# An adaptive FFN kernel on one Trainium2 core: the order of TensorE's first product, and small work moved from VectorE to GpSimd and ScalarE

## The chip, the cores and the metric

The kernel runs on one core of one Trainium2 chip. The core has five engines with their own instruction streams, which wait for one another by semaphores: TensorE (PE in the rows, PEld for its weight loads), VectorE (DVE), ScalarE (ACT), GpSimd (POOL) and SyncE (SP), which here issues most of the DMA transfers. A "q" behind an engine's name marks an instruction that its sequencer handles, such as the issue of a transfer. The metric is the device time of one execution, in microseconds (us).

## The reference

x has 128 samples of 32 channels by 256 values. Each sample picks one of 200 weight matrices (32 by 32) by its condition and mixes its channels with it. The result goes through two quantized linear layers with a GELU between them (256 to 1024 to 256), and is added to x.

```python
    return jnp.einsum('bct,bcd->bdt', x, w)
...
    def _act_quant(x):
        scale = 127.0 / jnp.clip(jnp.max(jnp.abs(x), axis=-1, keepdims=True), EPS)
        return jnp.clip(jnp.round(x * scale), -128.0, 127.0) / scale

    def _weight_quant(w):
        scale = 1.0 / jnp.clip(jnp.mean(jnp.abs(w)), EPS)
        return jnp.clip(jnp.round(w * scale), -1.0, 1.0) / scale
...
    h = _bitlinear(x, w1)
    h = jax.nn.gelu(h)
    return _bitlinear(h, w2)
x = x + _L0_ffn_ref(_L0_cond_ref(x, itok_B_1_198, L0_cond_weights), L0_ffn_w1, L0_ffn_w2)
```

`_bitlinear` is the product of the two quantized operands. The maxima run over one row (one channel of one sample), the means over a whole weight matrix. Nothing can be rounded before the maximum of its row, or the mean of its matrix, is known.

## The kernel before

The 4096 rows of x are 32 tiles of 128 rows (four samples each). Tiles go in pairs for the first part and in quads (four tiles) for the loops. Per tile s, with k = s mod 4 for the buffers:

- *mix_pair* (TensorE, L365): y of a pair of tiles, x times a block diagonal matrix `mix` of the chosen weights. `mix[0]` and `mix[1]` hold a quad each.
- *pair_max, pair_step, pair_h_scale, pair_inv* (VectorE, L572 to L585): the row maxima of y, the step y_step, the factor h_scale for the GELU, and y_inv for the rounding.
- *round_pair* (ScalarE, L799): y times y_inv, rounded by adding a large constant, into y_mag. *turn_pair* (TensorE, L347) transposes y_mag, *copy_pair* (VectorE, L591) copies it into y_t.
- *up* (TensorE, L388): the first layer into h_ps, which has two buffers. *gelu* (ScalarE, L808): scaled by h_scale, into g. It waits for up, for h_scale and for the rounding of the tile four before.
- *tile_max, tile_rec* (VectorE, L596, L605): maximum of g and its reciprocal. *guard_tile, o_scale_tile, round_tile* (GpSimd, L304, L300, L308): g_inv, the output's factor o_scale, and g rounded to g_int.
- *turn* (TensorE, L405): g_int transposed into gt_ps, one buffer. *copy_turned* (ScalarE, L815) copies it into g_t. *down* (TensorE, L426): the second layer. *result* (VectorE, L613): times o_scale, plus x; SyncE stores pairs of tiles.

The order on each engine is written by hand. In TensorE's loop a step is: up of tile s, down of tile s-4, on even tiles the turn and the mix of later pairs, turn of tile s-2. On VectorE, `stage1_step` does an even tile and with it the pair work of two pairs ahead; `step` does an odd tile. The last quad stands outside the loops, and the last tile is split in halves so that VectorE and GpSimd round one half each (L783, L329).

Before the loops both weight matrices are loaded, their mean magnitudes taken (ScalarE and VectorE one part each), the weights rounded, clipped to -1, 0 or 1, transposed by TensorE and copied. For w2, GpSimd rounds both halves (L289), VectorE clips them (L650, into w2_tern), TensorE turns them (L525), VectorE and ScalarE copy one half each into w2_t (L756, L873). For the first two quads GpSimd gathers the weight rows tile by tile, and VectorE's *spread* (L645) multiplies a pair's rows with own_block into the diagonal blocks. For the other quads, GpSimd gathers whole samples (L281), which go to a DRAM tensor and come back as blocks, SyncE's *load_mix*. The gather's row numbers come from the conditions, clamped by VectorE (*clamp_conditions*).

SyncE loads w1 in two halves, x of tiles 0 and 1, w2 in four quarters (each behind the landing of an earlier load), x of tiles 2 and 3 and then x by quads (L188). The load of a quad waits until the x before it has landed. At the end it stores tiles 28 and 29 together (L238), behind two additions on GpSimd (L335), then tiles 30 and 31 one by one (L241).

Of the kernel before, what the change touches and what calls it, by code (L numbers as in the profile page):

```python
# [23 lines left out]
def adaln_ffn(nc: bass.Bass, x: bass.AP, cond: bass.AP, cond_w: bass.AP,  # L24
# [19 lines left out]
    with ExitStack() as ctx:  # L44
# [76 lines left out]
        mix_ready = sem("mix_ready")  # L121
# [15 lines left out]
        unit_ready, act_step = sem("unit_ready"), sem("act_step")  # L137
        w1_t_ps, w2_clipped, w2_t_ps = sem("w1_t_ps"), sem("w2_clipped"), sem("w2_t_ps")
# [3 lines left out]
        w1_ready, w2_ready = sem("w1_ready"), sem("w2_ready")  # L142
        dve_step = sem("dve_step")
# [35 lines left out]
        def _(sp):  # L179
# [23 lines left out]
            sp.dma_start(w1_tiles[:, half:HK, :], w1_rows[:, half:HK, :]).then_inc(w1_in_b, 16)  # L203
            load_x(0, 2).then_inc(x_first, 16)
# [32 lines left out]
            sp.wait_ge(sum_added, 2)  # L237
            sp.dma_start(out_rows[:, TILES - 4:TILES - 2, :], x_tiles[:, TILES - 4:TILES - 2, :]).then_inc(stored, 16)  # L238
# [7 lines left out]
        def _(pool):  # L246
# [39 lines left out]

            pool.wait_ge(w2_scale_ready, 1)
# [51 lines left out]
        def _(pe):  # L339
# [12 lines left out]
            def mix_pair(quad, parity, n):  # L352
# [3 lines left out]
                if isinstance(quad, int) and quad <= 1:  # L356
                    pe.wait_ge(mix_ready, pair)
# [85 lines left out]
            def step(i, k, stage1_n=None, parity=0):  # L443
                s = QUAD * i + k
                up(s, k, 2 * i + k // 2)
# [3 lines left out]
                turn(s - 2, (k - 2) % RING)  # L449

# [66 lines left out]
            up(2, 2, 1)  # L517

# [42 lines left out]
        def _(dve):  # L561
# [109 lines left out]
            def stage1_step(i, k, pair, n):  # L671
# [9 lines left out]
                pair_h_scale(1 - n)  # L681
# [4 lines left out]
            for place, value in ((sample_sel, 1.0), (ident_w, 1.0), (own_block, 1.0), (ident, 1.0)):  # L686
# [9 lines left out]
            dve.wait_ge(cond_col_in, 16)  # L696
            clamp_conditions(cond_col[:, :], cond_col_i[:, :], cond_col_wrap[:, :],
                             cond_col_f[:, :]).then_inc(cond_col_ready, 1)
# [6 lines left out]
                                    apply_absolute_value=True).then_inc(w1_part_dve, 1)  # L705
            dve.wait_ge(w1_sum_ps, 1)
# [31 lines left out]
            pair_inv(1, 1)
            dve.wait_ge(w2_sum_ps, 1)
            weight_scale(o_ps[:, 0:2], w2_mean, w2_scale, w2_scale_ready)  # L740
            spread(2)
# [177 lines left out]
```

## Time and profile before

| | |
|---|---|
| median of 3 runs | 110.56 us (110.48 to 112.3) |
| profiled execution | 110.12 us, its span 108.3 us |
| TensorE busy | 92.5 us, 85% of the span (weight loads 64.4 us) |
| VectorE busy | 88.8 us, 82% |
| ScalarE busy | 83.6 us, 77% |
| GpSimd busy | 67.2 us, 62% |
| granted TensorE clock | 0.995 over the span, the upper level (2.4 GHz) |
| chain that ended last | TensorE 31%, VectorE 25%, ScalarE 16%, issue 14%, DMA 5%, GpSimd 4% |

The span runs from the first to the last instruction; the execution's time holds a little more around it. Busy times are unions of the instructions' spans, and neighbours on one engine overlap, so an operation is priced below by the distance from its start to the start of the next one where that is what the engine pays. In a timeline row, the bracket is the idle time of the engine just ahead, and what ended it. Spans on GpSimd are rough.

### The profile page before, as it was taken

To read this page: it belongs to the slowest core of one execution; us is meant where nothing else is said; L and a number is where in the kernel's file an instruction comes from. 1 tells how busy PE (TensorE), PEld (TensorE's weight loads), DVE (VectorE), ACT (ScalarE), POOL (GpSimd) and SP (SyncE) were. 2 spreads that over 40 slices of the span, in tenths; PEclk is the share of its full clock that TensorE was granted. 3 is DMA by queue.
4 is the path that set the end of the run, shared out by engine and by line. 5 is a ranking of instruction groups with operands and counts; after the bars stand their busy time and mean duration, and the time that the engine had idled before them with its cause. 6 is when DMAs were issued, how large, how long until landed. Compare 5 with 4: busy or idle time off the path is not lost.

```text
span 108.3 us, 2523 instructions
## 1 busy us (share of the span) xinstructions
PE 92.5 (85%) x681; PEld 64.4 (60%) x681; DVE 88.8 (82%) x218; ACT 83.6 (77%) x109; POOL 67.2 (62%) x122
## 2 busy tenths in 40 slices
PE   0769596695999998999899989998999895999870
PEld 0347463362767675767576757675767574677650
DVE  3286989989698979897989798979897989799850
ACT  3224576587798998889888988898889888899930
POOL 6476766883837484748474847484748474857860
PEclk9999999999999999999999999999999999999998
DMA  2897488752005340634062407340202020203025
GB/s 33 260 306 248 158 256 338 212 191 42 0 0 178 116 121 6 163 128 115 9 185 106 115 6 176 115 115 6 97 0 97 0 97 0 97 3 103 0 97 194
DMA packets 14427, 12.15 MB, mean 112 GB/s; under 512 B 4308, under 2 KB 13652, under 8 KB 14420
## 3 DMA queue, kind: packets, MB, share of 16 engines
q1 hardware_dynamic: 13840, 11.41, 34.0%
q0 software_dynamic: 400, 0.66, 2.1%
q8 instruction: 3, 0.05, 0.2%
q14 instruction: 4, 0.03, 0.1%
q10 hardware_dynamic: 180, 0.00, 0.1%
HBM read 7.34 MB, written 4.72 MB: 111 GB/s over the span
## 4 chain that ended last, share of the span: by engine, by line
PE 31%; DVE 25%; ACT 16%; issue 14%; DMA 5%; POOL 4%; ACTq 0%; SPq 0%; DVEq 0%; POOLq 0%
PE h_ps L388 10%; PE o_ps L426 10%; ACT g L808 8%; DVE y_max L572 6%; ACT g_t L815 6%; DMA w_in<-in_w 5%; DVE g_max L596 5%; PE y_ps L365 4%; DVE y_t L591 4%; ACT y_mag L799 2%; POOL g_int L308 2%; PE gt_ps L405 2%; DVE x_all L613 2%; DVE y_step L577 1%; PE yt_ps L347 1%
## 5 line engine op out<-in xcount | busy, mean ns | idle before, releaser
L596 DVE TENSOR_REDUCE g_max<-g 128x1 f32<-128x1024 f32 x31 | 37.6, 1213 | 3.7 <-ACT g L808 3.6
L308 POOL TENSOR_SCALAR g_int<-g,g_inv 128x1024 int8<-128x1024 f32 x31 | 34.6, 1117 | 2.8
L808 ACT ACTIVATE g<-h_ps,h_scale 128x1024 f32<-128x1024 f32 x31 | 34.6, 1116 | 2.2 <-PE h_ps L388 2.1
L815 ACT ACTIVATE g_t<-gt_ps 128x1024 bf16<-128x1024 int8 x30 | 30.7, 1023 | 3.9 <-PE gt_ps L405 3.9
L388 PE MATMUL h_ps<-w_t,y_t 128*128 128x512 bf16 x124 | 31.9, 379 | 1.4 <-DVE w_t L650 1.1
L426 PE MATMUL o_ps<-w_t,g_t 128*128 128x256 bf16 x224 | 29.1, 273 | 1.7 <-DVE x_all L613 1.6
L426 PEld LDWEIGHTS o_ps<-w_t,g_t 128*128 128x128 bf16 x224 | 21.1, 98 | 12.8 <-issue 4.3
L304 POOL TENSOR_SCALAR g_inv<-g_rec 128x1 f32<-128x1 f32 x31 | 6.9, 222 | 24.7 <-DVE g_rec L605 24.2
L613 DVE SCALAR_TENSOR_TENSOR x_all<-o_ps,o_scale,x_all 128x256 f32 (+1 forms) x28 | 13.5, 483 | 4.7 <-PE o_ps L426 1.8
L799 ACT ACTIVATE y_mag<-y_ps,y_inv 128x256 f32<-128x256 f32 x30 | 12.6, 470 | 5.4 <-DVE y_inv L582 5.4
L388 PEld LDWEIGHTS h_ps<-w_t,y_t 128*128 128x128 bf16 x124 | 10.7, 98 | 9.5 <-DVE w_t L650 1.3
L365 PE MATMUL y_ps<-x_all,mix 128*128 (+1 forms) x60 | 16.3, 394 | 0.0
L405 PE MATMUL gt_ps<-ident,g_int 128*128 128x128 f16 x120 | 11.6, 219 | 1.2 <-ACT g_t L815 1.2
L300 POOL TENSOR_SCALAR o_scale<-g_max,w_unit 128x1 f32<-128x1 f32 x32 | 10.1, 314 | 3.3
L405 PEld LDWEIGHTS gt_ps<-ident,g_int 128*128 128x128 f16 x120 | 9.1, 98 | 3.6 <-issue 1.3
L365 PEld LDWEIGHTS y_ps<-x_all,mix 128*128 128x128 f32 x60 | 10.2, 190 | 0.9
L572 DVE TENSOR_REDUCE y_max<-y_ps 128x2 f32<-128x512 f32 x15 | 10.2, 681 | 0.4 <-PE y_ps L365 0.4
L271 POOL DMA_INDIRECT mix_rows<-in_cond_w,row_of x8 | 7.8, 974 | 3.5 <-issue 2.1
L347 PE MATMUL yt_ps<-ident,y_mag 128*128 128x128 f16 x60 | 5.8, 220 | 2.3 <-ACT y_mag L799 2.3
L347 PEld LDWEIGHTS yt_ps<-ident,y_mag 128*128 128x128 f16 x60 | 4.4, 98 | 3.5 <-ACT y_mag L799 3.0
L591 DVE TENSOR_SCALAR y_t<-yt_ps 128x512 bf16<-128x512 f16 x15 | 6.2, 415 | 0.0
L605 DVE RECIPROCAL g_rec<-g_max 128x1 f32<-128x1 f32 x32 | 5.1, 159 | 0.6
(105 smaller groups left out, 73.1 us busy)
## 6 DMA issues: line engine op xcount, KB each, us to landing
out<-x_all SPq DMA_DIRECT2D x15, 256.0 KB, 2.2
x_all<-in_x SPq DMA_DIRECT2D x7, 512.0 KB, 3.6
w_in<-in_w SPq DMA_DIRECT2D x2, 512.0 KB, 4.9
w_in<-in_w SPq DMA_DIRECT2D x4, 256.0 KB, 3.5
x_all<-in_x SPq DMA_DIRECT2D x2, 256.0 KB, 5.1
mix_dram<-mix_samples SPq DMA_DIRECT2D x1, 512.0 KB, 2.7
mix<-mix_dram SPq DMA_DIRECT2D x24, 16.0 KB, 1.7
out<-x_all SPq DMA_DIRECT2D x2, 128.0 KB, 2.0
```

Of the source, the lines that this page charges most:

```text
L308: nc.gpsimd.tensor_scalar(g_int[:, k, :], g[:, k, :], g_inv[:, k:k + 1], 1.0, ALU.mult, ALU.mult).then_inc(g_int_ready, 1)
L347: ins = nc.tensor.transpose(yt_ps[:, (e * DK + c) * P:(e * DK + c + 1) * P], halves(y_mag[:, n, e * D + c * P:e * D + (c + 1) * P]), ident ...
L365: ins = nc.tensor.matmul(y_ps[:, e * D:(e + 1) * D], diag[:, k * P:(k + 1) * P], x_all[:, bass.ds((2 * pair + e) * D, D)], start=True, sto ...
L388: ins = nc.tensor.matmul(h_ps[k % 2][:, n * HALF:(n + 1) * HALF], y_t[:, k // 2, (k % 2) * D + c * P:(k % 2) * D + (c + 1) * P], w1_t[:, c ...
L405: ins = nc.tensor.transpose(turned[:, c * P:(c + 1) * P], pairs[:, c * P:(c + 1) * P], ident[:, :])
L426: ins = nc.tensor.matmul(sums[:, 0:D], every_other(g_t[:, k, :], c // 2, c % 2), w2_t[:, c, :], start=(c == 0), stop=(c == HK - 1))
L572: nc.vector.tensor_reduce(y_max[:, 2 * n:2 * n + 2], y_ps[:, :].rearrange("p (e t) -> p e t", e=2), AX.X, ALU.max, apply_absolute_value=Tr ...
L596: nc.vector.tensor_reduce(g_max[:, k:k + 1], g[:, k, :], AX.X, ALU.max, apply_absolute_value=True).then_inc(g_max_done, 1)
L613: nc.vector.scalar_tensor_tensor(row, sums[:, 0:D], o_scale_of(s, k), row, ALU.mult, ALU.add).then_inc(result_ready, 1)
L799: ins = nc.scalar.activation(y_mag[:, n, e * D:(e + 1) * D], y_ps[:, e * D:(e + 1) * D], ACT.Copy, scale=y_inv[:, 2 * n + e:2 * n + e + 1] ...
L808: nc.scalar.activation(g[:, k, :], h_ps[k % 2][:, :], ACT.Gelu_apprx_tanh, scale=h_scale[:, k:k + 1]).then_inc(g_ready, 1)
L815: nc.scalar.activation(g_t[:, k, :], turned[:, 0:H // 2].bitcast(I8), ACT.Copy).then_inc(g_t_ready, 1)
```

## The change

What it does, by engine:

- TensorE: in a step, up of tile s+1 stands at the foot instead of up of tile s at the head. In the start, up of tile 3 stands ahead of the turns of w2, and up of tile 4 between the turns of g of tiles 0 and 1. The first turn of g waits for VectorE's half of w2_t alone, the loop for ScalarE's half.
- GpSimd: does the spreads of pairs 2 and 3, only the first half of w2's rounding, and from tile 4 on the h_scale of a pair, behind the guard of an even tile. o_scale comes behind the rounding.
- VectorE: loses those spreads and, in the loop, h_scale. The steps of w2's scale are set between those of pair 1. The first clip of w2 comes ahead of the maximum of pair 2. The second clamp of the conditions comes behind the sums of w1.
- ScalarE: rounds the second half of w2, between the GELUs of tiles 1 and 2, and issues the store of tiles 28 and 29.
- SyncE: waits for the first half of w1 ahead of the load of x of tiles 0 and 1.

```diff
             sp.dma_start(w1_tiles[:, half:HK, :], w1_rows[:, half:HK, :]).then_inc(w1_in_b, 16)
+            sp.wait_ge(w1_in_a, 16)
             load_x(0, 2).then_inc(x_first, 16)
...
-            sp.wait_ge(sum_added, 2)
-            sp.dma_start(out_rows[:, TILES - 4:TILES - 2, :], x_tiles[:, TILES - 4:TILES - 2, :]).then_inc(stored, 16)
...
+            pool.wait_ge(own_block_ready, 1)
+            spread(2)
             pool.wait_ge(w2_scale_ready, 1)
-            for c in range(DK):
-                nc.gpsimd.tensor_scalar(w2_int[:, c * H:(c + 1) * H], w2_in[:, c * H:(c + 1) * H], w2_scale[:, :], 1.0,
-                                        ALU.mult, ALU.mult).then_inc(w2_rounded, 1)
+            nc.gpsimd.tensor_scalar(w2_int[:, 0:H], w2_in[:, 0:H], w2_scale[:, :], 1.0,
+                                    ALU.mult, ALU.mult).then_inc(w2_rounded, 1)
...
+            def h_scale_pair(n):
+
+                nc.gpsimd.tensor_scalar(h_scale[:, 2 * n:2 * n + 2], y_max[:, 2 * n:2 * n + 2], EPS, w1_unit[:, :],
+                                        ALU.max, ALU.mult).then_inc(h_scale_ready, 1)
...
+            with pool.Fori(1, QUADS - 1):
                 for k in range(QUAD):
                     pool.wait_ge(g_rec_done, scaled)
                     pool.reg_add(scaled, scaled, 1)
                     guard_tile(k)
-                    o_scale_tile(k)
+                    if k % 2 == 0:
+                        h_scale_pair(1 - k // 2)
                     pool.wait_ge(g_inv_ready, guarded)
                     pool.reg_add(guarded, guarded, 1)
                     round_tile(k)
+                    o_scale_tile(k)
...
                 s = QUAD * i + k
-                up(s, k, 2 * i + k // 2)
                 down(s - 4, k)
                 if stage1_n is not None:
                     stage1(i + 1, parity, stage1_n)
                 turn(s - 2, (k - 2) % RING)
+                if not isinstance(s, int) or s < TILES - 1:
+                    up(s + 1, (k + 1) % QUAD, 2 * i + (k + 1) // 2)
...
-            dve.wait_ge(cond_col_in, 16)
-            clamp_conditions(cond_col[:, :], cond_col_i[:, :], cond_col_wrap[:, :],
-                             cond_col_f[:, :]).then_inc(cond_col_ready, 1)
...
+            act.wait_ge(w2_scale_ready, 1)
+            nc.scalar.activation(w2_int[:, H:2 * H], w2_in[:, H:2 * H], ACT.Copy,
+                                 scale=w2_scale[:, :]).then_inc(w2_rounded_act, 1)
...
+            act.wait_ge(sum_added, 2)
+            nc.scalar.dma_start(out_rows[:, TILES - 4:TILES - 2, :],
+                                x_all[:, (TILES - 4) * D:(TILES - 2) * D].rearrange("p (n t) -> p n t", n=2)
+                                ).then_inc(stored, 16)
```

VectorE in the start, from the reciprocal of tile 0 to the maximum of tile 3; line numbers of the kernel before, then of the changed one. mix is the spread of pair 3, w_tern the clips, w_t the copy of w2's first half.

```order
L605 RECIPROCAL g_rec<-g_max 128x1
L572 TENSOR_REDUCE y_max<-y_ps 128x2
L577 TENSOR_SCALAR y_step<-y_max 128x2
L582 RECIPROCAL y_inv<-y_step 128x2
L650 TENSOR_SCALAR w_tern<-w_int 128x1024 x2
L596 TENSOR_REDUCE g_max<-g 128x1
L605 RECIPROCAL g_rec<-g_max 128x1
L645 TENSOR_TENSOR mix<-mix_rows,own_block 128x256
L756 COPY w_t<-gt_ps 128x1024
L596 TENSOR_REDUCE g_max<-g 128x1
L591 TENSOR_SCALAR y_t<-yt_ps 128x512
L572 TENSOR_REDUCE y_max<-y_ps 128x2
```

```order
L644 RECIPROCAL g_rec<-g_max 128x1
L689 TENSOR_SCALAR w_tern<-w_int 128x1024
L611 TENSOR_REDUCE y_max<-y_ps 128x2
L616 TENSOR_SCALAR y_step<-y_max 128x2
L621 RECIPROCAL y_inv<-y_step 128x2
L689 TENSOR_SCALAR w_tern<-w_int 128x1024
L635 TENSOR_REDUCE g_max<-g 128x1
L644 RECIPROCAL g_rec<-g_max 128x1
L799 COPY w_t<-gt_ps 128x1024
L635 TENSOR_REDUCE g_max<-g 128x1
L630 TENSOR_SCALAR y_t<-yt_ps 128x512
L644 RECIPROCAL g_rec<-g_max 128x1
```

One clip moved ahead of y_max of pair 2, the spread went, and the reciprocal of tile 2 now comes ahead of y_max of pair 3.

GpSimd behind the rounding of w2, in the changed kernel; the kernel before has g_inv, o_scale and g_int for each tile here and no mix.

```order
L301 TENSOR_SCALAR w_int<-w_in,w_scale 128x1024
L316 TENSOR_SCALAR g_inv<-g_rec 128x1
L320 TENSOR_SCALAR g_int<-g,g_inv 128x1024
L295 TENSOR_TENSOR mix<-mix_rows,own_block 128x256
L312 TENSOR_SCALAR o_scale<-g_max,w_unit 128x1
L316 TENSOR_SCALAR g_inv<-g_rec 128x1
L320 TENSOR_SCALAR g_int<-g,g_inv 128x1024
```

The spread of pair 3 stands between the rounding of tile 0 and the operations of tile 1.

TensorE in the same stretch, from the mix of pair 2 to the last turn ahead of the loop, before and changed; w_tern are the turns of w2, g_int those of g, h_ps the products up.

```order
L365 MATMUL y_ps<-x_all,mix 128x256 x2
L388 MATMUL h_ps<-w_t,y_t 128x512 x4
L525 MATMUL gt_ps<-ident,w_tern 128x128 x8
L525 MATMUL o_ps<-ident,w_tern 128x128 x8
L388 MATMUL h_ps<-w_t,y_t 128x512 x4
L347 MATMUL yt_ps<-ident,y_mag 128x128 x4
L365 MATMUL y_ps<-x_all,mix 128x256 x2
L405 MATMUL gt_ps<-ident,g_int 128x128 x8
```

```order
L400 MATMUL y_ps<-x_all,mix 128x256 x2
L423 MATMUL h_ps<-w_t,y_t 128x512 x8
L563 MATMUL gt_ps<-ident,w_tern 128x128 x8
L563 MATMUL o_ps<-ident,w_tern 128x128 x8
L380 MATMUL yt_ps<-ident,y_mag 128x128 x4
L400 MATMUL y_ps<-x_all,mix 128x256 x2
L440 MATMUL gt_ps<-ident,g_int 128x128 x4
L423 MATMUL h_ps<-w_t,y_t 128x512 x4
L440 MATMUL gt_ps<-ident,g_int 128x128 x4
```

Up of tile 3 joined up of tile 2 ahead of w2's turns, and up of tile 4, which opened the loop, stands between the two turns of g.

## Rows read from the trace of the kernel before

**Rows 1.** Timeline, one round: start us, us, engine line operation out<-in shapes [idle <-releaser].

```profile
66.75 1.22 DVE L596 TENSOR_REDUCE g_max<-g 128x1 f32<-128x1024 f32 x1 [0.39 <-ACT g L808]
68.94 0.17 DVE L577 TENSOR_SCALAR y_step<-y_max 128x2 f32<-128x2 f32 x1
69.01 0.22 DVE L585 TENSOR_SCALAR h_scale<-y_max,w_unit 128x2 f32<-128x2 f32 x1
69.14 0.16 DVE L582 RECIPROCAL y_inv<-y_step 128x2 f32<-128x2 f32 x1
69.34 0.84 ACT L799 ACTIVATE y_mag<-y_ps,y_inv 128x256 f32<-128x256 f32 x2 [0.28 <-DVE y_inv L582]
69.47 0.29 POOL L300 TENSOR_SCALAR o_scale<-g_max,w_unit 128x1 f32<-128x1 f32 x1
69.86 1.12 POOL L308 TENSOR_SCALAR g_int<-g,g_inv 128x1024 int8<-128x1024 f32 x1
70.97 1.13 ACT L808 ACTIVATE g<-h_ps,h_scale 128x1024 f32<-128x1024 f32 x1
```

**Rows 2.** Timeline of the start, from the mix of pair 2 on.

```profile
17.94 1.13 PE L365 MATMUL y_ps<-x_all,mix 128*128 128x256 f32 x4
19.07 0.15 DVE L605 RECIPROCAL g_rec<-g_max 128x1 f32<-128x1 f32 x1
19.14 0.67 DVE L572 TENSOR_REDUCE y_max<-y_ps 128x2 f32<-128x512 f32 x1
19.84 0.17 DVE L577 TENSOR_SCALAR y_step<-y_max 128x2 f32<-128x2 f32 x1
20.05 0.17 DVE L582 RECIPROCAL y_inv<-y_step 128x2 f32<-128x2 f32 x1
20.13 0.74 DVE L650 TENSOR_SCALAR w_tern<-w_int 128x1024 bf16<-128x1024 int16 x2
20.16 0.79 POOL L300 TENSOR_SCALAR o_scale<-g_max,w_unit 128x1 f32<-128x1 f32 x1
20.79 1.21 DVE L596 TENSOR_REDUCE g_max<-g 128x1 f32<-128x1024 f32 x1
22.52 0.42 DVE L645 TENSOR_TENSOR mix<-mix_rows,own_block 128x256 f32<-128x256 f32 x1 [0.33 <-issue]
22.87 0.68 DVE L756 COPY w_t<-gt_ps 128x1024 bf16<-128x1024 bf16 x1
25.85 0.16 DVE L582 RECIPROCAL y_inv<-y_step 128x2 f32<-128x2 f32 x1
27.67 1.13 ACT L808 ACTIVATE g<-h_ps,h_scale 128x1024 f32<-128x1024 f32 x1
```

**Rows 3.** DMA issues from 12.8 to 13.5 us: count, KB each, us to landing.

```profile
x_all<-in_x SPq DMA_DIRECT2D x1, 512.0 KB, 4.9
```

**Rows 4.** Chain of waits, its second piece: start us, us, what.

```profile
1.29 5.74 DMA w_in<-in_w
```

**Rows 5.** Timeline of the end.

```profile
91.72 1.02 ACT L815 ACTIVATE g_t<-gt_ps 128x1024 bf16<-128x1024 int8 x1
93.18 1.11 ACT L808 ACTIVATE g<-h_ps,h_scale 128x1024 f32<-128x1024 f32 x1 [0.44 <-PE h_ps L388]
95.95 0.22 POOL L304 TENSOR_SCALAR g_inv<-g_rec 128x1 f32<-128x1 f32 x1 [1.16 <-DVE g_rec L605]
101.80 0.97 POOL L329 TENSOR_SCALAR g_int<-g,g_inv 128x512 int8<-128x512 f32 x1
104.18 0.72 POOL L335 TENSOR_TENSOR x_all<-scaled_sum,x_all 128x256 f32<-128x256 f32 x1 [0.35 <-ACT scaled_sum L828]
104.89 0.48 DVE L613 SCALAR_TENSOR_TENSOR x_all<-h_ps,o_scale,x_all 128x256 f32<-128x256 f32 x1 [0.39 <-PE h_ps L434]
104.93 0.40 SPq L238 DMA_DIRECT2D out<-x_all  x1
105.39 0.96 SPq L241 DMA_DIRECT2D out<-x_all  x2
```

More of the change, by code:

```diff
@@ L309, in round_tile @@
                                         ALU.mult, ALU.mult).then_inc(g_int_ready, 1)
-            pool.wait_ge(unit_ready, 2)
-            with pool.Fori(0, QUADS - 1):
+            def h_scale_pair(n):
+                nc.gpsimd.tensor_scalar(h_scale[:, 2 * n:2 * n + 2], y_max[:, 2 * n:2 * n + 2], EPS, w1_unit[:, :],
+                                        ALU.max, ALU.mult).then_inc(h_scale_ready, 1)
+            pool.wait_ge(g_rec_done, 1)
+            guard_tile(0)
+            pool.wait_ge(g_inv_ready, 1)
+            round_tile(0)
+            spread(3)
+            pool.wait_ge(unit_ready, 2)
+            o_scale_tile(0)
+            for k in range(1, QUAD):
+                pool.wait_ge(g_rec_done, k + 1)
+                guard_tile(k)
+                pool.wait_ge(g_inv_ready, k + 1)
+                round_tile(k)
+                o_scale_tile(k)
+            with pool.Fori(1, QUADS - 1):
                 for k in range(QUAD):
@@ L324, in _ @@
                 guard_tile(k)
+                if k == 0:
+                    h_scale_pair(1)
                 pool.wait_ge(g_inv_ready, tile)
@@ L355, in mix_pair @@
                 pe.wait_ge(x_in, 16 * quad + 16)
-                if isinstance(quad, int) and quad <= 1:
-                    pe.wait_ge(mix_ready, pair)
+                if isinstance(quad, int) and pair == 1:
+                    pe.wait_ge(mix_ready, 1)
+                elif isinstance(quad, int) and quad == 1:
+                    pe.wait_ge(mix_ready_pool, pair - 1)
                 else:
@@ L517, in _ @@
             up(2, 2, 1)
+            up(3, 3, 1)
             pe.wait_ge(w2_clipped, 2)
@@ L680, in stage1_step @@
                 pair_step(pair, n)
-                pair_h_scale(1 - n)
+                if isinstance(s, int):
+                    pair_h_scale(1 - n)
                 pair_inv(pair, n)
@@ L735, in _ @@
             pair_max(1, 1)
+            dve.wait_ge(w2_sum_ps, 1)
+            nc.vector.tensor_reduce(w2_mean[:, :], o_ps[:, 0:2], AX.X, ALU.add).then_inc(w2_mean_done, 1)
             pair_step(1, 1)
+            dve.wait_ge(w2_mean_done, 1)
+            nc.vector.tensor_scalar(w2_mean[:, :], w2_mean[:, :], EPS, None, ALU.max).then_inc(w2_mean_done, 1)
+            pair_inv(1, 1)
+            dve.wait_ge(w2_mean_done, 2)
+            nc.vector.reciprocal(w2_scale[:, :], w2_mean[:, :]).then_inc(w2_scale_ready, 1)
             pair_h_scale(1)
[L738 to L741, printed above, removed]
             tile_max(0, 0)
@@ L745, in _ @@
             tile_rec(0, 0)
+            dve.wait_ge(w2_rounded, 1)
+            clip(w2_tern[:, 0:H], w2_int[:, 0:H]).then_inc(w2_clipped, 1)
             pair_max(2, 0)
@@ L748, in _ @@
             pair_inv(2, 0)
-            for c in range(DK):
-                dve.wait_ge(w2_rounded, c + 1)
-                clip(w2_tern[:, c * H:(c + 1) * H], w2_int[:, c * H:(c + 1) * H]).then_inc(w2_clipped, 1)
+            dve.wait_ge(w2_rounded_act, 1)
+            clip(w2_tern[:, H:2 * H], w2_int[:, H:2 * H]).then_inc(w2_clipped, 1)
             tile_max(1, 1)
             tile_rec(1, 1)
-            spread(3)
             dve.wait_ge(w2_t_ps, 1)
@@ L757, in _ @@
                                   gt_ps[:, :].bitcast(BF16)).then_inc(w2_ready, 1)
-            stage1_step(0, 2, 3, 1)
+            tile_max(2, 2)
+            copy_pair(2, 0)
+            tile_rec(2, 2)
+            pair_max(3, 1)
+            pair_step(3, 1)
+            pair_h_scale(0)
+            pair_inv(3, 1)
             step(0, 3)
```

32 lines of the change are left out of this document (23 added, 9 removed).

## Prediction

> **What bounds the kernel now.** I read the page first: TensorE is busy 85% of the span, VectorE 82%, ScalarE 77%, so no engine is simply full, and what counts is which waits close into a loop. The chain of waits then shows three stretches: a start in which VectorE carries most of the steps, a long regular part, and an end. The timeline prices each of them.
>
> In the regular part one round (two tiles) is a closed loop [rows 1]. VectorE takes the maximum of an even tile's g at 66.75, turns and reduces the next pair, writes y_step at 68.94 and y_inv at 69.14. ScalarE rounds y with that at 69.34, copies a turned g, and starts the next even GELU at 70.97, which ends 1.13 later at 72.10; then the next maximum begins. So a round takes about 5.4 us, and only what stands on this loop sets its length. y_step is written in 0.17, ends at 69.11, and y_inv, which waits for it, starts at 69.14: the h_scale instruction at 69.01 sits inside that wait.
>
> In the start, ScalarE, TensorE and VectorE all wait for the x of quad 1: its load lands 4.9 us after an issue at about 13 [rows 3], which is about when TensorE mixes pair 2, at 17.94 [rows 2]. From there VectorE goes almost without a break from y_max of pair 2 (19.14) to y_inv of pair 3 (25.85), and behind that ScalarE rounds pair 3, copies, and starts the GELU of tile 4 at 27.67 [rows 2]. That GELU opens the regular part, so whatever VectorE saves between 19.14 and 25.85 comes off the kernel's time, and whatever it saves ahead of 19.14 does not, while the x load stays where it is.
>
> At the end, the GELU of tile 28 waits 0.44 for the product that feeds it [rows 5], since TensorE stands at the turn of pair 15 first. The last tile's result is ready at 104.89 + 0.48 = 105.37, but the store queue has just issued the 256 KB store at 104.93, and its last two issues take 0.96 from 105.39, about 0.48 each, so the last one goes out at about 105.87 [rows 5].
>
> **The change, part by part.** *TensorE's order in the loop.* Up of tile s+1 moves from the head of the next step to the foot of this one. Inside the loop that is the same sequence, cut at another place, so a round keeps its 5.4 us: 0. It matters only at the two ends, below.
>
> *h_scale to GpSimd.* In the loop y_inv still waits for y_step. In the start there is one place with no h_scale between the two: 19.84 to 20.05, spacing 0.21 [rows 2], against 68.94 to 69.14, spacing 0.20, with one between [rows 1]. So VectorE's part of the loop gets no shorter: 0. The cover is the other way round: h_scale now stands on GpSimd after the guard of the even tile, where o_scale stood at 69.47, the next operation 0.39 later at 69.86 [rows 1], so h_scale is written at about 69.86 and the GELU that needs it starts at 70.97. Slack 1.1 us: 0. o_scale goes behind the rounding; it is needed four tiles, two rounds, later: 0.
>
> *The start, VectorE between y_max of pair 2 and y_inv of pair 3.* Three things go. The spread of pair 3 with the idle time before it: 0.33 idle plus the spacing 22.52 to 22.87, 0.35, together 0.68 [rows 2]. One of the two clips of w2, which take 20.13 to 20.79, so 0.33 each: the first now goes ahead of y_max of pair 2. There VectorE loses the spread of pair 2, by the same spacing 0.35, so the clip fits into time in which VectorE would wait for x; without that cover it costs 0.33. Added is one reciprocal (tile 2) between the turn's copy and y_max of pair 3, 0.07 by the spacing 19.07 to 19.14 [rows 2]. Sum -0.33 - 0.68 + 0.07 = -0.94.
>
> Against it stands one new meeting. The second clip is due at 20.13. On GpSimd the reciprocal of tile 0 (19.07, about 0.35 earlier without the spread of pair 2, so 18.7) releases a guard and then the rounding, from about 19.3, which takes 1.12 [rows 1], to 20.4, and behind it now the spread of pair 3, 0.72 by the addition of the same size in [rows 5], to about 21.1. So the clip falls into a long GpSimd instruction, as no clip did before. The rows show that such neighbours exclude each other: an o_scale that takes 0.29 in the loop took 0.79 beside the clips (20.16, ending just behind them), and VectorE's own spread at 22.52 stood idle 0.33 beside GpSimd's small operations [rows 1, 2]. The cost lies between 0 (no meeting) and about 1.0 (clip held from 20.13 until 21.1). I take 0.45, near the observed 0.33, somewhat more because these GpSimd instructions are longer. The start then gives -0.94 + 0.45 = -0.49.
>
> The Trainium skill (SBUF — State Buffer, section Who interferes with whom) says that a VectorE instruction in a two-port mode and a GpSimd instruction cannot run together, and that the one that starts first keeps the ports until it is done. The o_scale row agrees for GpSimd as the second; by that rule the clip would wait for the whole rest of the rounding, or of the spread behind it, 0.3 to 1.0, and the sum below would end between 109.2 and 109.9; by the 0.33 row alone it would be 109.2.
>
> *The rest of the start.* Half of w2 is rounded by ScalarE instead of GpSimd, between the GELUs of tiles 1 and 2, where ScalarE waits for TensorE, and up of tile 4 ahead of the second turn fills a wait of TensorE for ScalarE's copy; neither is behind the VectorE steps above: 0. The wait of SyncE for the first half of w1 delays x of tiles 0 and 1; the second half of w1 landed 5.74 us after 1.29 [rows 4] with 256 KB of x beside 1024 KB of w1. Bounds: 0, or in proportion to the bytes 5.74 x 256/1280 = 1.1 sooner. The clamp of the conditions moves from ahead of the first sum of w1 into a wait. But all of this lies ahead of the x load of quad 1: 0, as long as that load lands no sooner. Queued behind the new wait are the loads of w2 and of x; if x of tiles 2 and 3 came later, the x of quad 1 would too, microsecond for microsecond.
>
> *The end.* Up of tile 28 now precedes the turn of pair 15, so its GELU starts at the end of ScalarE's copy, 91.72 + 1.02 = 92.74, or a little sooner, instead of 93.18: 0.44 or more, to some 0.65 for the guard of tile 28 on GpSimd, which waited 1.16 for VectorE at 95.95. But h_scale now stands ahead of the rounding there, 0.39. From there GpSimd's own order runs to the last half tile at 101.80, which shows no idle time before it [rows 5]. Net 0.05 to 0.3; I take 0.25. The 256 KB store goes to ScalarE's queue, so the last store no longer stands behind it: 105.87 - 105.39 = 0.48, of which I take 0.46. End: -0.71.
>
> **Sum.** -0.49 - 0.71 = -1.20. The profiled execution took 110.12 around a span of 108.3, so 108.9 in its terms; the median of the runs shown is 110.56, 0.44 above it, so 109.4 as a median.
>
> **The rivals.** *No meeting on the ports*: the clip finds GpSimd between two instructions, or the two do not disturb each other. Then the start gives 0.94 and the time is 110.56 - 0.94 - 0.71 = 108.9. For it: spans on GpSimd are rough and a few tenths decide; against it the 0.79 row.
>
> *x comes sooner.* If w1's second half lands up to 1.1 sooner and the loads behind it move with it, TensorE mixes pair 2 earlier, by perhaps 0.5, and the clip ahead of the spread: 108.9 - 0.5 = 108.4, down to 108.0. Against it: the load of quad 1 took 4.9 us for 512 KB beside the gather of the samples, and the change moves neither.
>
> *x comes later.* The load of tiles 0 and 1 is issued some 3 us later; if that shifts x of quad 1 by 0.7, the time is 110.1.
>
> *Slower than before: GpSimd's h_scale stops the GELU.* Slack is 1.1 us; if GpSimd reached h_scale more than that later (it now also carries o_scale behind each rounding), every round would grow by the excess. The regular part has 12 rounds; an excess of 0.2 gives 2.4, so 109.4 + 2.4 = 111.8. Against it: two roundings of 1.12 and five small operations of about 0.39 each [rows 1] come to some 4.2 us in a round of 5.4.
>
> **How the numbers follow.** Forecast (meeting on the ports, 109.1 to 109.9) 0.57; no meeting (108.9) 0.22; x sooner (108.0 to 108.4) 0.11; x later (110.1) 0.06; GpSimd too late 0.04. The predicted time is 109.4, and the range 108.2 to 110.2 leaves out the last case and the lower part of x sooner. Over 2% (about what a measurement of this kernel can tell from no change) faster means under 108.35: most of x sooner and a little of no meeting, 0.12. Over 2% slower means over 112.8: 0.02. Within: 0.86.
>
> **What would show it.** Right: rounds of 5.4 us in both, the GELU of tile 4 at about 27.2, the second clip starting behind a GpSimd instruction with idle time before it, no idle time before the GELU of tile 28, and the last store issued as soon as its result is written. Wrong: pair 2 mixed clearly away from 17.9, the clip starting at once, a GELU waiting for GpSimd, or a round that is not 5.4.

## The result and the profile after

The changed kernel takes 109.47 us as a median of 20 runs (109.04 to 111.28), the kernel before, measured beside it, 110.56 (20 runs, 110.17 to 112.4). The ratio is 0.9896 with a 95% interval of 0.9871 to 0.9920: some 1.1 us faster, within 2%. Some executions of every kernel are one to two us later, and the four profiles that caught one (e2, e3, e8 and e9 below) show TensorE's first products at about half the pace (1.89 in place of 1.04 us for the four of tile 0, at a granted clock of 1.00, the upper level of 2.4 GHz, either way); the medians hold such executions, the ratios leave them out, and of those four profiles only distances behind the mix of pair 2 are read.

The profiled execution took 109.42 (span 107.6), against 110.12 (108.3). The page's line of busy shares and its line of the chain that ended last, after:

```profile
PE 93.3 (87%) x681; PEld 64.5 (60%) x681; DVE 89.1 (83%) x203; ACT 84.4 (78%) x110; POOL 70.2 (65%) x136
...
PE 25%; DVE 23%; ACT 21%; issue 14%; POOL 7%; DMA 5%; ACTq 1%; DVEq 0%; SPq 0%; POOLq 0%
```

VectorE carries 15 instructions fewer and is busy 0.3 us longer. That is the trail: something on it became longer. The regular part is not the place. One round after, beside [rows 1]:

```profile
66.92 1.22 DVE L635 TENSOR_REDUCE g_max<-g 128x1 f32<-128x1024 f32 x1 [0.39 <-ACT g L856]
...
69.11 0.17 DVE L616 TENSOR_SCALAR y_step<-y_max 128x2 f32<-128x2 f32 x1
69.31 0.17 DVE L621 RECIPROCAL y_inv<-y_step 128x2 f32<-128x2 f32 x1
...
69.63 0.32 POOL L325 TENSOR_SCALAR h_scale<-y_max,w_unit 128x2 f32<-128x2 f32 x1
...
71.14 1.12 ACT L856 ACTIVATE g<-h_ps,h_scale 128x1024 f32<-128x1024 f32 x1
```

From the maximum to y_inv it takes 2.39, before 69.14 - 66.75 = 2.39; from there to the GELU 1.83 in both. h_scale is there 1.2 us ahead of the GELU that reads it. From the GELU of tile 4 to that of tile 27 the kernel takes 61.94 (27.83 to 89.77), before 61.93.

The start, from the mix of pair 2 on, after, against [rows 2] (selected rows):

```profile
17.90 1.13 PE L400 MATMUL y_ps<-x_all,mix 128*128 128x256 f32 x4
18.39 0.41 DVE L689 TENSOR_SCALAR w_tern<-w_int 128x1024 bf16<-128x1024 int16 x1
19.00 1.12 POOL L320 TENSOR_SCALAR g_int<-g,g_inv 128x1024 int8<-128x1024 f32 x1
19.07 0.69 DVE L611 TENSOR_REDUCE y_max<-y_ps 128x2 f32<-128x512 f32 x1 [0.27 <-PE y_ps L400]
19.80 0.34 DVE L616 TENSOR_SCALAR y_step<-y_max 128x2 f32<-128x2 f32 x1
20.08 0.62 POOL L295 TENSOR_TENSOR mix<-mix_rows,own_block 128x256 f32<-128x256 f32 x1
20.18 0.17 DVE L621 RECIPROCAL y_inv<-y_step 128x2 f32<-128x2 f32 x1
20.26 0.72 DVE L689 TENSOR_SCALAR w_tern<-w_int 128x1024 bf16<-128x1024 int16 x1
20.90 1.21 DVE L635 TENSOR_REDUCE g_max<-g 128x1 f32<-128x1024 f32 x1
...
24.26 0.15 DVE L644 RECIPROCAL g_rec<-g_max 128x1 f32<-128x1 f32 x1
24.33 0.67 DVE L611 TENSOR_REDUCE y_max<-y_ps 128x2 f32<-128x512 f32 x1
24.82 1.12 POOL L320 TENSOR_SCALAR g_int<-g,g_inv 128x1024 int8<-128x1024 f32 x1
25.04 0.92 DVE L616 TENSOR_SCALAR y_step<-y_max 128x2 f32<-128x2 f32 x1
26.00 0.16 DVE L621 RECIPROCAL y_inv<-y_step 128x2 f32<-128x2 f32 x1
...
27.83 1.12 ACT L856 ACTIVATE g<-h_ps,h_scale 128x1024 f32<-128x1024 f32 x1
```

The mix stands where it stood (17.90, before 17.94), y_step of pair 3 starts 0.60 sooner (25.04, before 25.64), and then takes 0.92 where it took 0.17. It ends at 25.96, right behind the rounding of tile 2 on GpSimd (24.82 + 1.12 = 25.94). The wait stands in the instruction's own time, not as idle time before it. y_step of pair 2 (0.34, ending at 20.14) does the same behind the rounding of tile 0 (20.12), and the second clip (0.72 against the first's 0.41) is longer beside the spread. So the GELU of tile 4 starts at 27.83, 0.16 later than before: the whole gain of the start is gone.

The end, after, against [rows 5]:

```profile
92.80 1.13 ACT L856 ACTIVATE g<-h_ps,h_scale 128x1024 f32<-128x1024 f32 x1
95.46 0.22 POOL L316 TENSOR_SCALAR g_inv<-g_rec 128x1 f32<-128x1 f32 x1 [0.27 <-DVE g_rec L644]
95.78 0.32 POOL L325 TENSOR_SCALAR h_scale<-y_max,w_unit 128x2 f32<-128x2 f32 x1
96.20 1.11 POOL L320 TENSOR_SCALAR g_int<-g,g_inv 128x1024 int8<-128x1024 f32 x1
...
101.61 0.76 POOL L362 TENSOR_SCALAR g_int<-g,g_inv 128x512 int8<-128x512 f32 x1
...
104.29 1.24 SPq L241 DMA_DIRECT2D out<-x_all  x2
104.54 0.41 ACTq L953 DMA_DIRECT2D out<-x_all  x1
104.65 0.48 DVE L652 SCALAR_TENSOR_TENSOR x_all<-h_ps,o_scale,x_all 128x256 f32<-128x256 f32 x1 [0.39 <-PE h_ps L469]
```

The GELU of tile 28 waits no more, and the last landing is at 107.19, before 107.86. Counted from the GELU of tile 27 (89.77, before 89.60) the end takes 17.42, before 18.26: 0.84 shorter.

### The profile page after: what moved, and what is told of

Read it like the earlier page. It is cut to its first block, busy times and chain, and to the rows that moved or that the text cites. A ratio compares the mean times of both kernels' runs of the same rounds, so it can differ in the third digit from the quotient of the medians.

```text
span 107.6 us, 2525 instructions
## 1 busy us (share of the span) xinstructions
PE 93.3 (87%) x681; PEld 64.5 (60%) x681; DVE 89.1 (83%) x203; ACT 84.4 (78%) x110; POOL 70.2 (65%) x136
## 4 chain that ended last, share of the span: by engine, by line
PE 25%; DVE 23%; ACT 21%; issue 14%; POOL 7%; DMA 5%; ACTq 1%; DVEq 0%; SPq 0%; POOLq 0%
ACT g L856 9%; ACT g_t L863 9%; DVE y_max L611 7%; PE h_ps L423 6%; PE o_ps L461 5%; DMA w_in<-in_w 5%; PE y_ps L400 4%; DVE y_t L630 4%; DVE g_max L635 4%; POOL g_int L320 3%; ACT y_mag L847 3%; DVE y_step L616 2%; DVE x_all L652 2%; PE h_ps L461 2%; PE h_ps L525 2%
## 5 line engine op out<-in xcount | busy, mean ns | idle before, releaser
L316 POOL TENSOR_SCALAR g_inv<-g_rec 128x1 f32<-128x1 f32 x31 | 7.0, 225 | 20.0 <-DVE g_rec L644 18.6
L652 DVE SCALAR_TENSOR_TENSOR x_all<-o_ps,o_scale,x_all 128x256 f32 (+1 forms) x28 | 13.5, 484 | 3.1 <-POOL o_scale L312 0.9
L312 POOL TENSOR_SCALAR o_scale<-g_max,w_unit 128x1 f32<-128x1 f32 x32 | 9.4, 293 | 3.0
```

Source lines behind the costliest of these rows:

```text
L652: nc.vector.scalar_tensor_tensor(row, sums[:, 0:D], o_scale_of(s, k), row, ALU.mult, ALU.add).then_inc(result_ready, 1)
```

## The experiments

Three distances, each read from the profiled execution, tell the runs apart: *a*, from y_inv of pair 2 to y_step of pair 3 (starts); *b*, from there to the GELU of tile 4; *c*, from the GELU of tile 27 to the last landing. All in us. Each ratio is to the kernel before on the same chip. The experiments ran on four chips (e1 to e4; e5 to e8; e9 to e11; e12): on the first three the kernel before has medians of 110.52 to 110.57, on e12's 111.34, so e12's times are not set beside the others'.

| kernel | median | ratio to before (95%) | a | b | c |
|---|---|---|---|---|---|
| before | 110.56 | | 5.59 | 2.03 | 18.26 |
| changed | 109.47 | 0.9896 (0.9871 to 0.9920) | 4.86 | 2.79 | 17.42 |
| e1 reciprocal back | 108.62 | 0.9885 (0.9817 to 0.9952) | 4.81 | 2.04 | 17.42 |
| e2 rounding waits | 108.66 | 0.9852 (0.9815 to 0.9888) | 4.86 | 2.04 | 17.43 |
| e3 clips first | 109.06 | 0.9806 (0.9756 to 0.9855) | 4.49 | 2.04 | 17.40 |
| e4 the end alone | 109.55 | 0.9917 (0.9879 to 0.9956) | 5.60 | 2.03 | 17.19 |
| e5 store back | 109.52 | 0.9923 (0.9902 to 0.9944) | 4.87 | 2.79 | 17.70 |
| e6 up back | 110.00 | 0.9955 (0.9936 to 0.9974) | 4.87 | 2.79 | 18.08 |
| e7 no wait for w1 | 109.81 | 0.9922 (0.9892 to 0.9952) | 4.87 | 2.79 | 17.44 |
| e8 clips first, tail | 108.06 | 0.9790 (0.9775 to 0.9806) | 4.49 | 2.03 | 17.18 |
| e9 the same, early x | 108.20 | 0.9791 (0.9759 to 0.9823) | 4.49 | 2.04 | 17.18 |
| e10 before, wait for w1 | 111.16 | 0.9957 (0.9914 to 1.0000) | 5.60 | 2.03 | 18.27 |
| e11 spread on VectorE | 108.59 | 0.9823 (0.9796 to 0.9851) | 4.84 | 2.03 | 17.41 |
| e12 e1, early x | 109.46 | 0.9833 (0.9755 to 0.9911) | 4.81 | 2.03 | 17.41 |

**e1, e2: what holds y_step of pair 3.** e1 puts the reciprocal of tile 2 back behind the maximum of pair 3, so that GpSimd is released later; e2 leaves it and lets GpSimd wait.

```diff
 e1, VectorE
-            tile_rec(2, 2)
             pair_max(3, 1)
+            tile_rec(2, 2)
 e2, GpSimd
                 pool.wait_ge(g_inv_ready, k + 1)
+                if k == 2:
+                    pool.wait_ge(y_step_done, 3)
                 round_tile(k)
```

> The changed kernel with one line moved: VectorE takes the reciprocal of tile 2 behind y_max of pair 3 again, as before the change, instead of ahead of it. In the changed kernel's trace y_step of pair 3 took 0.92 (from 25.04), beside a GpSimd rounding of tile 2 that ran from 24.82 to 25.94. Theory A (the two exclude each other, and the early reciprocal releases the rounding just ahead of y_step): the rounding starts behind y_step, which takes 0.17 again, y_inv of pair 3 starts at about 25.2 instead of 26.00, the GELU of tile 4 at about 27.0 instead of 27.83, and the time is some 0.8 below the changed kernel's, about 108.7. Theory B (y_step is late by VectorE's own order or by its wait for y_max, not by GpSimd): y_step stays long and the time stays at about 109.5.

> The changed kernel with VectorE's order untouched, but GpSimd waits for y_step of pair 3 before it rounds tile 2. Theory A (exclusion): y_step takes 0.17 though the reciprocal still stands ahead of y_max; GELU of tile 4 at about 27.1, about 108.7 us. Theory B (VectorE's own order): nothing changes at y_step, 109.5. If both this and the run with the reciprocal behind y_max give the same gain, the meeting with the rounding is the cause and not the reciprocal's place.

Timeline of e1, then of e2, at y_step of pair 3:

```profile
24.90 0.17 DVE L616 TENSOR_SCALAR y_step<-y_max 128x2 f32<-128x2 f32 x1
...
25.38 1.12 POOL L320 TENSOR_SCALAR g_int<-g,g_inv 128x1024 int8<-128x1024 f32 x1
```

```profile
26.92 0.17 DVE L618 TENSOR_SCALAR y_step<-y_max 128x2 f32<-128x2 f32 x1
...
27.26 1.12 POOL L320 TENSOR_SCALAR g_int<-g,g_inv 128x1024 int8<-128x1024 f32 x1 [0.65 <-DVE y_step L618]
```

Both take y_step back to 0.17 and *b* back to 2.04, the one with the reciprocal behind, the other with it ahead. So neither the reciprocal nor its place costs the 0.75, but the rounding that it lets go. The times of e1 that enter its ratio are 108.51 to 108.66; those of the changed kernel 109.04 to 109.53, and one of 110.36. By the ratios alone e1 and e2 can't be told from the changed kernel, since the intervals overlap; it is *b*, with y_step's own row, that carries the conclusion.

**e3: the second clip.** e1, and GpSimd waits for both clips ahead of its spread.

```diff
+            pool.wait_ge(w2_clipped, 2)
             spread(3)
```

> The kernel with the reciprocal of tile 2 behind y_max of pair 3, and in addition GpSimd waits for the second clip of w2 before it spreads pair 3. In the changed kernel that clip took 0.72 (from 20.26) beside the spread (20.08 to 20.70), against 0.41 for the first clip. Theory A: the clip takes 0.41, the maximum of tile 1 starts 0.3 sooner, and the GELU of tile 4 comes 0.3 before that of the kernel with the reciprocal moved alone: about 26.7, about 108.4 us. Rival: the clip is as long as before or another wait (ScalarE's copy of w2, the mix of pair 3 behind the later spread) takes the 0.3: about 108.7.

Timeline of e3:

```profile
22.02 0.41 DVE L690 TENSOR_SCALAR w_tern<-w_int 128x1024 bf16<-128x1024 int16 x1
...
22.51 0.61 POOL L295 TENSOR_TENSOR mix<-mix_rows,own_block 128x256 f32<-128x256 f32 x1 [0.63 <-DVE w_tern L690]
```

The clip takes 0.41, *a* falls by 0.32, and the times in the ratio lie between 107.95 and 108.29. The meeting of clip and spread costs 0.32, and the later spread puts back nothing in *a* or *b*.

**e11: was the spread worth moving?** e1 with the spread of pair 3 on VectorE again.

```diff
 GpSimd
-            spread(3)
...
 VectorE
             tile_rec(1, 1)
+            spread(3)
```

> The changed kernel with the reciprocal of tile 2 behind the maximum of pair 3 (108.6 on its own) and the spread of pair 3 back on VectorE, where the kernel before has it, behind the reciprocal of tile 1. My theory: VectorE's row to GELU of tile 4 gets 0.42 us of spread and gives back the 0.31 by which GpSimd's spread lengthens the second clip (0.72 beside it, 0.41 without): 0.1 us slower, 108.7. The working of the prediction (0.68 for the spread with its wait, against 0.45 for the meeting): 0.2 to 0.25 slower, 108.85. Rival (VectorE has slack there, since its w2 copy waits for TensorE's turns of w2): 0.3 faster, 108.3.

The times in the ratio are 108.53 to 108.62, where e1 has 108.51 to 108.66 on another chip with the same median of the kernel before, and *a* is 4.84 against 4.81: no difference. Timeline of e11:

```profile
18.14 1.13 PE L401 MATMUL y_ps<-x_all,mix 128*128 128x256 f32 x4 [0.87 <-DMA x_all<-in_x]
...
20.32 0.41 DVE L690 TENSOR_SCALAR w_tern<-w_int 128x1024 bf16<-128x1024 int16 x1
...
21.97 0.42 DVE L685 TENSOR_TENSOR mix<-mix_rows,own_block 128x256 f32<-128x256 f32 x1
22.31 0.68 DVE L801 COPY w_t<-gt_ps 128x1024 bf16<-128x1024 bf16 x1
```

The spread costs VectorE 0.34 there (21.97 to 22.31), and the clip, with no spread on GpSimd to wait for, is 0.31 shorter: an even trade. And no idle time stands before this spread, where 0.33 stood before [rows 2].

**e4, e5, e6: the end.** e4 is the kernel before with the order of TensorE and the store of the changed one; e5 is the changed kernel with the 256 KB store back on SyncE; e6 the changed kernel with up back at the head of the step.

```diff
 e4 and, the other way round, e6: TensorE's step
-                up(s, k, 2 * i + k // 2)
                 down(s - 4, k)
...
                 turn(s - 2, (k - 2) % RING)
+                if not isinstance(s, int) or s < TILES - 1:
+                    up(s + 1, (k + 1) % QUAD, 2 * i + (k + 1) // 2)
 e4 and, the other way round, e5: the store of tiles 28 and 29
-            sp.dma_start(out_rows[:, TILES - 4:TILES - 2, :], ...
+            nc.scalar.dma_start(out_rows[:, TILES - 4:TILES - 2, :], ...
```

> The kernel before with two parts of the change alone: up of tile s+1 at the foot of TensorE's step (the start keeps its order, up of tile 4 behind both turns of g), and the store of tiles 28 and 29 issued by ScalarE. If the end alone carries the change's gain (the changed kernel's GELU of tile 4 stood 0.16 later than before, its last store landed 0.67 sooner): about 109.6 to 109.8, as fast as the changed kernel or nearly, with the rounding of tile 28 even a little sooner since h_scale does not stand ahead of it. If the start's parts carry some of the gain: 110.0 or more.

> The changed kernel with one thing undone: the 256 KB store of tiles 28 and 29 goes out on SyncE's queue again, ahead of the two stores of tiles 30 and 31. My theory (the stores' issues stand in one row on SyncE, and the last one sets the end): the last landing comes 0.4 to 0.5 us later against the last result than in the changed kernel (there 2.5 us behind the start of the last result's instruction, before 3.0), so about 109.9 us where the changed kernel has 109.5. Rival (the store was hidden; the gain of the end comes from the GELUs alone): 109.5. The granted clock and the start should not move: GELU of tile 4 at 27.8.

> The changed kernel with the first product back at the head of each step, ahead of the turn (tile 4's too). My theory: in the loop nothing changes (two rounds in 10.8 us), the start does not care by more than 0.1 us, and GELU of tile 28 waits again for its product, some 0.44 us: about 109.9 us. Rival A (the order of TensorE's queue is hidden everywhere): 109.5. Rival B (the first product ahead of the turn is what the start wants, since GELU of tile 4 then does not stand behind a turn): start sooner by up to 0.4, end later by 0.44, so 109.5 too, but with GELU of tile 4 at 27.4 and an idle stretch ahead of GELU of tile 28.

e4 brings about as much as the whole change, with *a* and *b* as before; its *c* is the shortest but for e8 and e9, since h_scale is still on VectorE there. In e6 *c* grows by 0.66 and the time by about 0.6; the GELU waits as it did:

```profile
92.05 0.40 PE L380 MATMUL yt_ps<-ident,y_mag 128*128 128x128 f16 x4 [1.28 <-ACT y_mag L845]
...
93.35 1.11 ACT L854 ACTIVATE g<-h_ps,h_scale 128x1024 f32<-128x1024 f32 x1 [0.44 <-PE h_ps L423]
```

The start of e6 is the same to 0.01 (GELU of tile 4 at 27.84), so up of tile 4 ahead of the turn brings nothing there. In e5 the two last issues take 0.95 from 104.62, and the last landing is 2.80 behind the start of the last result, in the changed kernel 2.54:

```profile
104.17 0.40 SPq L240 DMA_DIRECT2D out<-x_all  x1
104.29 0.48 DVE L654 SCALAR_TENSOR_TENSOR x_all<-h_ps,o_scale,x_all 128x256 f32<-128x256 f32 x1 [0.39 <-PE h_ps L471]
104.62 0.95 SPq L243 DMA_DIRECT2D out<-x_all  x2
```

*c* grows by 0.28, less than the 0.4 to 0.5 expected. In the time this is not seen: the start of the profiled e5 was 0.39 sooner (GELU of tile 4 at 27.44), and its ratio overlaps that of the changed kernel.

**e7, e10, e9, e12: the wait for w1, and x.** e7 takes SyncE's wait out of the changed kernel, e10 puts it alone into the kernel before. e9 and e12 ask for x of quad 1 earlier.

```diff
 e7, and e10 the other way round: SyncE
-            sp.wait_ge(w1_in_a, 16)
             load_x(0, 2).then_inc(x_first, 16)
 e9 and e12: SyncE (the counts behind it are one load lower)
-            load_x(2, QUAD - 2).then_inc(x_in, 16)
-            sp.wait_ge(x_in, 16)
+            load_x(2, QUAD - 2).then_inc(x_first, 16)
             load_x(QUAD, QUAD).then_inc(x_in, 16)
```

> The changed kernel with SyncE's wait for the first half of w1 taken out, so that x is asked for as early as before. My theory (the second half of w1 lands 0.6 us later again, but what the front gained was lost at the load of x for tiles 4 to 7, which lands at 17.86 and gates the mix of pair 2): 109.5, the mix of pair 2 at 17.9, the first GELU of tile 0 at 14.5 to 14.6, GELU of tile 4 within 0.15 of 27.83. Rival A (the front's 0.6 us is worth something): up to 110.1. Rival B (x is then asked for and lands sooner, and the whole start moves up): 109.0 or less with the mix of pair 2 before 17.6.

> The kernel before with one line added: SyncE waits for the first half of w1 ahead of its first load of x. My theory as predicted (the front's gain is lost at the load of x for tiles 4 to 7): no change against the kernel before, about 110.4, with the mix of pair 2 at 17.9. Rival (the kernel before starts late in part of its executions, past the landing of x, and the earlier front takes that away: the kernels without the wait spread over 0.8 to 1.2 us in their undisturbed runs, those with it over 0.2 to 0.5): 0.2 to 0.3 us faster, 110.2, with the undisturbed runs closer together.

Without the wait the nine times of e7's ratio spread evenly from 109.02 to 110.25; with it twelve of thirteen lie between 109.04 and 109.53 (and the four of e5, on e7's chip, between 109.26 and 109.56). But the wait alone doesn't bring the times together: the five of e10's ratio lie from 108.96 to 110.14, those of the kernel before beside it from 109.41 to 110.56. Timelines of TensorE in e7, then in e10:

```profile
18.08 0.40 PE L379 MATMUL yt_ps<-ident,y_mag 128*128 128x128 f16 x4 [1.06 <-ACT y_mag L846]
18.32 1.08 PE L399 MATMUL y_ps<-x_all,mix 128*128 128x256 f32 x4
```

```profile
16.45 0.40 PE L348 MATMUL yt_ps<-ident,y_mag 128*128 128x128 f16 x4 [1.06 <-ACT y_mag L800]
16.69 1.08 PE L366 MATMUL y_ps<-x_all,mix 128*128 128x256 f32 x4
```

In e7 x of quad 1 had landed at 17.96, but the mix came behind TensorE's turn at 18.32. In e10's profiled execution x landed at 15.84, the mix came at 16.69, and the whole execution took 108.96, though e10 was expected to leave the mix at 17.9. In e11 (above) TensorE stood idle 0.87 for x until 18.14. So the mix of pair 2 waits for the later of two things, x and the front, and which it is changes with the execution. The ratios leave open how much the wait is worth on average: e10 says 0 to 0.95 us, e7 against the changed kernel about 0.3 with intervals that overlap.

> Three edits on the changed kernel: the reciprocal of tile 2 behind the maximum of pair 3, GpSimd waits for both clips ahead of its spread of pair 3, and in the last steps GpSimd computes the last pair's h_scale ahead of its wait for the reciprocal of tile 28, not between that tile's guard and its rounding. The first two alone gave 107.95 to 108.3 in their undisturbed runs. My theory: GpSimd is idle 0.27 us ahead of that guard, so h_scale (0.32) nearly vanishes there, the rounding of tile 28 starts 0.2 to 0.25 us sooner and TensorE's wait of 0.39 us for it shrinks by as much: 107.9 to 108.0. Rival (another wait ends there as late, VectorE's results or the GELUs' chain): no change, 108.2.

> The kernel of the run before (clips ahead of GpSimd's spread, h_scale ahead of the wait in the tail), and x for tiles 4 to 7 is asked for right behind x for tiles 2 and 3, not after that load has landed (issue at about 8.8 us in place of 12.9). My theory (in undisturbed runs that load, landed at 17.86, is what holds the mix of pair 2 at 17.9): it lands by 16, the mix of pair 2 starts behind its turn at 17.5 to 17.6, and the start is 0.2 to 0.35 us sooner: 107.7 to 107.8 where the kernel without the edit has 108.0. Rival A (the load takes bandwidth from x of tiles 2 and 3 and from w2, whose later landing puts the start back): 108.2 or more, with the mix of pair 1 later than 14.4. Rival B (the mix is held by ScalarE's y_mag and the turn, not by x): 108.0, the mix of pair 2 at 17.9.

> The changed kernel with the reciprocal of tile 2 behind the maximum of pair 3 (108.51 to 108.66 on its own, undisturbed) and with x for tiles 4 to 7 asked for right behind x for tiles 2 and 3, without the other two edits. Open after the kernel with all of them, which gained nothing: whether x holds the start. My theory (the start goes by the later of x for tiles 4 to 7 and of TensorE's turn of pair 1): x lands by 15, the mix of pair 2 follows its turn at once, 17.4 to 17.6 in place of 17.95, GELU of tile 4 at 26.6 to 26.7 in place of 26.94, 108.3; where the first products of TensorE run as in the shortest fronts (first GELU at 13.4 in place of 14.5) the start is up to 1 us sooner, 107.5. Rival (what the earlier load gains, the transfers behind it or VectorE's w2 work give back): the mix of pair 2 at 17.4 to 17.6, but GELU of tile 4 at 26.9 and 108.6.

e8 adds to e3 one move on GpSimd's end:

```diff
+            h_scale_pair(1)
             for k in range(QUAD - 1):
...
-                if k == 0:
-                    h_scale_pair(1)
```

```profile
95.64 0.31 POOL L325 TENSOR_SCALAR h_scale<-y_max,w_unit 128x2 f32<-128x2 f32 x1
96.04 0.22 POOL L316 TENSOR_SCALAR g_inv<-g_rec 128x1 f32<-128x1 f32 x1
96.37 1.11 POOL L320 TENSOR_SCALAR g_int<-g,g_inv 128x1024 int8<-128x1024 f32 x1
```

From the guard to the rounding it takes 0.33, in the changed kernel 0.74, and *c* is 0.22 shorter than in e3. The times don't show that much (107.94 to 108.22 in e8's ratio, 107.95 to 108.29 in e3's). e8 has the lowest median of all and is 2.1% below the kernel before.

e9 gains nothing over e8, and e12's ratio overlaps e1's. Timeline of e12, where x of quad 1 landed at 14.92:

```profile
14.21 0.43 DVE L686 TENSOR_TENSOR mix<-mix_rows,own_block 128x256 f32<-128x256 f32 x1 [0.85 <-DMA mix_rows<-in_cond_w,row_of]
14.73 1.10 PE L402 MATMUL y_ps<-x_all,mix 128*128 128x256 f32 x4 [0.35 <-issue]
...
18.14 1.08 PE L402 MATMUL y_ps<-x_all,mix 128*128 128x256 f32 x4
```

With the earlier load beside it, the gathered rows of tile 3 landed at 14.11, in e1 at 12.87. The spread of pair 1 waits for them (0.85), the mix of pair 1 comes at 14.73 (e1: 14.05), and that of pair 2 at 18.14, later than in e1 (17.95). In e9's profile that gather landed at 13.72, in the eleven others that have it on record, none of them with the earlier load, at 12.34 to 13.12. The rival of e9 was right that other transfers give way: x of tiles 2 and 3 landed at 13.56 in e12 and 13.57 in e9 (13.08 in e1). But what lands last ahead of the mix of pair 1 is the gather, which it didn't name.

## Why the prediction held in the number and not in the start

The predicted 109.4 is the measured 109.47, but two of its steps missed, the start (by 0.65) and the offset (by 0.44), and with an end 0.13 better they nearly cancel. That the number is so close is luck; what was right is the list of places where the time would move, not what each is worth.

- *The start, -0.49.* It gave back 0.16 instead (GELU of tile 4 at 27.83, not at about 27.2): *a* fell by 0.73, *b* grew by 0.76, y_inv of pair 2 came 0.17 later behind its mix, and the mix 0.04 sooner. The step that failed is "one reciprocal (tile 2) between the turn's copy and y_max of pair 3, 0.07". Its own time is that; what was left out is what it releases. GpSimd got tile 2's reciprocal ahead of the maximum of pair 3, not behind it, began to round 0.2 ahead of y_step, and y_step stood for 0.75 more (e1, e2: *b* 2.79 to 2.04). The same happened in small to y_step of pair 2 (0.34 for 0.17). The text asked whom the moved clip would meet, not whom the two-column operation behind a moved release would meet.
- *The meeting of the second clip, +0.45.* Right in kind, 0.32 in size (e3). It showed in the clip's own time, not as idle time ahead of it. The rounding ran from 19.00, not from 19.3, so it was over by the clip and held y_step of pair 2, and the clip met the spread alone. The first clip was free, as forecast: y_max behind it still waited 0.27. With both meetings gone *a* falls by 1.10 (e3), where the terms without them make 0.94.
- *The spread, -0.68.* The price was read rightly from the row, but e11 shows that moving it bought nothing by itself: 0.34 saved on VectorE, 0.31 lost again on the clip. The 0.33 of idle time ahead of it was gone with the spread still on VectorE, when GpSimd was idle there. So the meeting that the move makes was worth as much as the move, and the two terms belonged together.
- *The front, 0.* Right for the two profiled executions (the first half microsecond of gain was swallowed at 17.9), not in general: in e7 the front and not x was last, and in e5, which starts like the changed kernel, x of quad 1 landed at 16.68 and the mix came at 17.24. The cover of that term holds only in some executions.
- *The loop, 0, and h_scale in it.* Right: rounds unchanged, slack 1.2 us for 1.1 forecast.
- *The end, -0.71.* Measured -0.84. Up ahead of the turn is worth 0.66 (e6): the prediction's 0.25, net of 0.39 for h_scale, stands for 0.64, the upper end of its 0.44 to 0.65. The GELU of tile 28 is 0.55 nearer to that of tile 27, and the two behind it also come closer (1.90 apart, before 2.02 and 1.96). h_scale ahead of the rounding costs 0.22 (e8), not 0.39. The store is worth 0.28 (e5), not 0.46; the rest of what the last landing gained against the last result (2.54, before 2.97) goes with the addition on GpSimd of tile 29's sum, which came 0.87 ahead of the last result instead of 0.71, behind a half rounding of 0.76 instead of 0.97; in e5, with the store on SyncE again, it let the store out 0.12 ahead of the last result, before 0.04 behind it. Up, h_scale and the store make 0.72 of the 0.84, and the 0.15 of the addition closes the sum to 0.03; no run takes the addition alone. Why the half rounding is shorter stays open.
- *The offset of 0.44.* The sum of 108.9 in the profiled run's terms is to be set against 109.42: 0.5 too low. The median of before lay 0.44 above its profiled execution, and adding that hid the miss, because the changed kernel's profiled execution lies at its own median. The changed kernel without the wait for w1 varies more (e7), but the kernel before with the wait still varies (e10); where the 0.44 comes from stays open.

The rivals: "no meeting" fell with the clip's 0.72, "x sooner" and "x later" with 17.90 (in the profiled execution; e5's is one of x sooner), "too late for the GELU" with the slack.

## What to carry to other kernels

When an instruction moves, follow what it lets go on the other engine, and ask what that then runs beside: the reciprocal cost 0.07 and what it released cost 0.75. In these runs a spread or a rounding on GpSimd was free only where no clip and no two-column scale operation of VectorE's critical row fell into it; one wait on GpSimd that lets the shorter operation pass first (0.75 in e2, 0.32 in e3) bought more than moving the spread (nothing in e11). And compare a forecast with the profiled execution before adding an offset to a median, else two misses can look like a hit.

## What the runs showed of the hardware that was not expected

A scale operation of two columns is held by GpSimd like a clip of a thousand. y_step, 128x2, takes 0.17 alone and took 0.34, 0.51, 0.52, 0.67, 0.92 and 0.93 beside a rounding on GpSimd, ending 0.02 to 0.03 behind it each time (25.96 and 25.94; 20.14 and 20.12). Two other kinds were not held. y_inv, a reciprocal of the same two columns, ran in its 0.17 from 20.18 in the middle of the spread (20.08 to 20.70), and the maxima ran as ever (19.07, 0.69 beside the rounding of 19.00). Nor was w_unit, 128x1, in the same form of operation as y_step. Timeline of the kernel before:

```profile
17.27 2.44 POOL L289 TENSOR_SCALAR w_int<-w_in,w_scale 128x1024 int16<-128x1024 f32 x2 [1.66 <-DVE w_scale L620]
...
18.68 0.14 DVE L743 TENSOR_SCALAR w_unit<-w_mean 128x1 f32<-128x1 f32 x1
```

The second of the two roundings runs from 18.6 to 19.71, and w_unit is over at 18.82.

The Trainium skill (VectorE: DVE Perf Modes, section What auto-detection actually checks) says that an operation with a single source takes the two-port mode if source and destination are in SBUF and their outermost non-unit dimensions are both even or equal. Two columns meet that, a single column has no such dimension, and the rows of y_step and w_unit agree. The Trainium skill (SBUF — State Buffer, section Who interferes with whom) says that a VectorE instruction in a two-port mode and a GpSimd instruction exclude each other; that puts y_step in the class of the clips, and its rows agree here too.
